# First norm and projections behind the first record places, attributes asked for at the top, a first part of 96 columns

## The chip, the cores and the metric

The kernel runs on one core of a Trainium2 chip. The core has five engines with a queue of their own each: PE (TensorE, matrix products and transposes), DVE (VectorE), ACT (ScalarE), POOL (GpSimd) and SP (SyncE, which here only issues DMAs); they meet through semaphores. The metric is the device time of one execution in microseconds (us), taken as the median of several runs. Lower is better.

## What is computed

Four layers of a graph network over one graph of 3125 nodes with 64 features and 100,000 edges, which are sorted by their destination; edge attributes have 64 features. Each layer takes the rectified norm of `x` and adds its result to `x`.

```python
edge_index = jnp.stack([src, dst])
edge_index_t = jnp.stack([src, dst], axis=1)
h = jnp.maximum(_layernorm(x, axis=-1), 0.0)
x = x + _L0_gnn_ref(h, edge_index_t, ...)               # attention over both directions of each edge, softmax by node
h = jnp.maximum(_layernorm(x, axis=-1), 0.0)
x = x + _L1_gnn_ref(h, edge_attr_64, ..., edge_index)   # means of neighbours and of edge attributes
h = jnp.maximum(_layernorm(x, axis=-1), 0.0)
x = x + _L2_gnn_ref(h, src, dst, ...)
h = jnp.maximum(_layernorm(x, axis=-1), 0.0)
x = x + _L3_gnn_ref(h, edge_index, ...)                 # attention with eight heads
return x

# in layer 0
ngl = (node_attr @ Wl.T).reshape(N, H, DH)
ngr = (node_attr @ Wr.T).reshape(N, H, DH)
gl, gr = ngl[src], ngr[dst]
score = (att * jax.nn.leaky_relu(gl + gr, SLOPE)).sum(-1)
# in layer 1
nbr_r = jax.ops.segment_sum(h_r, dst, num_segments=n) * inv_deg     # h_r: the edge attributes
```

The change concerns the front of the kernel alone: the first norm, the two projections of layer 0 (`Wl`, `Wr`), and the sorting of the edge attributes by destination, from which layer 1 later takes `nbr_r`.

## The kernel before

The program is written out engine by engine in five blocks; each engine runs its own list in order, and waits (`wait_ge`) on semaphores that others raise (`then_inc`). There is no scheduler: the order in the code is the order on the engine.

Nodes lie as 25 chunks of 128 (`NC` = 25 buckets, `P` = 128 partitions). The edges lie as 128 rows of `EC` = 784 columns. Two things have to happen to each edge before the layers can use it.

*Records.* An edge's attributes and its node's place within the chunk are copied to a record in DRAM (`rec`), in groups sorted by destination chunk. Which record an edge goes to is its *place*. DVE counts the edges of each bucket (line 1030, 25 counts over 784 columns), PE sums the counts (lines 1914 to 1922), DVE makes small tables of them (one of them is `ltab`, the last group of each bucket) and then works out the places, `places(a, e)`, for the columns `a` to `e` (lines 1055 to 1070): for each of the 25 buckets a mask (1059), a predicated copy (1061) and a running sum (1063). It does so in two parts: columns 0 to `EC1` first, then the rest. `EC1` is `SG1` x 16, with `SG1` = 13 that is 208 columns. Each part ends by raising `rows`.

The scattering is a pipeline of three engines over 98 groups of `GT` = 8 columns, in two buffers (q = 0, 1). ACT's `stage(i, q)` waits until the buffer's scatters have landed (`scat0`, `scat1`), issues a DMA for eight columns of attributes (line 876, 256 KB) and copies the columns' places into the buffer (877, 878). POOL's `scatter_recs` waits for the attributes and the copies, does a tiny operation on `pdum` that holds it in order (line 736, `hold`), and issues eight indirect DMAs (743), one a column. ACT waits for `rows` 1 before its first stage and for `rows` 2 before stage `SG1`. Before its first hold POOL also waits for the blank-fill DMAs.

*Fills.* SP fills the record memory with blanks: one DMA of 7200 KB early (line 545), then, once `ltab` is there (wait in 547 to 550), 25 of 288 KB for the last groups (554). Behind these come the zero fills of `own0` (13.8 MB) and `own3` (lines 557, 558).

*The norm and the projections.* Before the counts, DVE computes the first norm (`norm(Hn, X)`, lines 994 to 1005) with a square root on ACT (854). PE transposes its result (1875), ACT copies the seven turned parts (848), and PE multiplies by `Wl` (1885). DVE takes that product (`GL`, line 1083) after the second part of the places, and then PE does the same with `Wr`. The weights are turned by PE (1862) and copied by ACT (862, 864) ahead of all this.

Later in the program DVE counts degrees and sorts (lines 1098 to 1439). Then comes the first attention (54 blocks): POOL gathers 32 rows of a table per block with indirect DMAs (786) into one of four buffers, and DVE takes the gathered rows from line 1507 on. In its first eight blocks DVE also finishes the last sort, piece by piece.

The first lines of ACT's list in the code, and POOL's start:

```python
sqrt_()                                   # waits for the norm's variance
act.wait_ge(S["wtp"], 1)                  # the turned weights
...
transposed(D, TH)
act.wait_ge(S["rows"], 1)
...
gp.wait_ge(S["blank"], 3)                 # POOL
gp.wait_ge(S["fill"], 16 * (1 + NC))
```

Of the kernel before, what the change touches and what calls it, by code (L numbers as in the profile page):

```python
# [31 lines left out]
GT = 8  # L32
# [5 lines left out]
NTS = NT + NC * GT  # L38
FULL = E // (GT * P)
SG = EC // (2 * GT)  # L40
SG1 = 13
EC1 = SG1 * 2 * GT
REC = 72
EPS, SLOPE = 1e-5, 0.2
# [45 lines left out]
def build(nc, t, out):  # L90
# [3 lines left out]
    with ctx:  # L94
# [274 lines left out]
        def after(eng, which, val):  # L369

            if not (isinstance(val, int) and val <= 0):
                eng.wait_ge(which, val)
# [466 lines left out]
        def _(act):  # L839
# [3 lines left out]
            def transposed(K, dst=None, frm=pt, part=range(-(-NC // 4))):  # L843
                for b in part:
                    m = min(4, NC - 4 * b) * P
                    act.wait_ge(S["tp"], ntc[0] + 1)
                    bank = (ntc[0] % 2) * 512
                    A.copy((T if dst is None else dst)[0:K, b * 512:b * 512 + m], frm[0:K, bank:bank + m]).then_inc(S["tc"], 1)
                    ntc[0] += 1

            def sqrt_():
                nln[0] += 1
                act.wait_ge(S["lnv"], nln[0])
                A.activation(st[:, 2, :], st[:, 1, :], ACT.Sqrt).then_inc(S["lns"], 1)

            def ff_up(n0, func, K, b1, part=range(8)):
                for g in part:
                    act.wait_ge(S["up"], n0 + g + 1)
                    A.activation(T2[0:K, g * 400:(g + 1) * 400], (pu, accw)[g % 2][0:K, 0:400], func, bias=b1[:]).then_inc(S["upc"], 1)
            sqrt_()  # L860
            act.wait_ge(S["wtp"], 1)
            A.copy(WT[0:D, :, :], pt[0:D, 0:5 * D].rearrange("p (k d) -> p k d", d=D)).then_inc(S["wtc"], 1)
            for k in (2, 4):
                A.copy(WT[D:2 * D, k, :], pt[D:2 * D, k * D:(k + 1) * D]).then_inc(S["wtc"], 1)
            transposed(D, TH)

            act.wait_ge(S["rows"], 1)

            def stage(i, q):
                after(act, S[f"scat{q}"], i * 16 * GT)  # L870
                c = bass.ds((i * 2 + q) * GT, GT)
                if isinstance(i, int) and i == SG - 1 and q == 1:
                    nc.scalar.dma_start(recst[:, q, 0:EF % GT, 0:D], attr_v[:, EF - EF % GT:EF, :]).then_inc(S[f"attr{q}"], 16)
                    nc.scalar.dma_start(recst[0:EX, q, EF % GT:EF % GT + 1, 0:D], attr_x).then_inc(S[f"attr{q}"], 16)
                else:
                    nc.scalar.dma_start(recst[:, q, :, 0:D], attr_v[:, c, :]).then_inc(S[f"attr{q}"], 16)
                nc.scalar.copy(recst[:, q, :, D:D + 1], lof[0][:, c].unsqueeze(2)).then_inc(S["recst"], 1)  # L877
                nc.scalar.copy(rowst[:, q, :], rowidx[:, c]).then_inc(S["recst"], 1)
            for q in range(2):
                stage(0, q)  # L880
            with act.Fori(1, SG1) as i:
                for q in range(2):
                    stage(i, q)
# [90 lines left out]
        def _(v):  # L974
# [3 lines left out]
            def link(ins):  # L978
                n[0] += 1
                ins.then_inc(S["v"], 1)  # L980
                v.wait_ge(S["v"], n[0])
# [37 lines left out]
            for l in range(2):  # L1019
# [3 lines left out]
                link(V.tensor_scalar(key_i[l], key_i[l], 7, None, ALU.logical_shift_right))  # L1023
                link(V.tensor_copy(bkf[l], key_i[l]))
                empty(bkf[l], 31.0)
            v.wait_ge(S["xin"], 32)
            norm(Hn[:], X[:])
            V.memset(vdum[:, 0:1], 0.0).then_inc(S["ev"], 1)
            for b in range(NC):
                V.tensor_scalar(mask[b % 2], bkf[0], float(b), 0.0, ALU.is_equal, ALU.add, accum_out=cnt[:, b:b + 1]).then_inc(S["cnt"], 1)  # L1030
                v.wait_ge(S["cnt"], b + 1)
# [40 lines left out]
            places(0, EC1)  # L1072
            V.tensor_copy(rowidx[:, 0:EC1], slot[0][:, 0:EC1]).then_inc(S["rows"], 1)
            link(V.tensor_tensor(off[:], off[:], cnt1[:], ALU.add))
            places(EC1, EC)
            link(V.tensor_copy(rowidx[:, EC1:EC], slot[0][:, EC1:EC]))
            v.wait_ge(S["pix"], 2)
# [779 lines left out]
        def _(pe):  # L1857
# [10 lines left out]
            def transposes(src, K, into=pt, part=range(-(-NC // 4))):  # L1868

                for b in part:  # L1870
                    if ntp[0] >= 2:
                        pe.wait_ge(S["tc"], ntp[0] - 1)
                    bank = (ntp[0] % 2) * 512
                    for j in range(min(4, NC - 4 * b)):
                        last = nc.tensor.transpose(into[0:K, bank + j * P:bank + (j + 1) * P], src[:, 4 * b + j, :], ident[:])
                    last.then_inc(S["tp"], 1)
                    ntp[0] += 1

            def product(parts, width):

                pe.wait_ge(S["tc"], ntp[0])
                for c in range(NC):
                    o = acc[:, c * width:(c + 1) * width]
                    for n, (TL, K, R) in enumerate(parts):
                        last = nc.tensor.matmul(o, TL[0:K, c * P:(c + 1) * P], R, start=n == 0, stop=n == len(parts) - 1)
                last.then_inc(S["lin"], 1)
# [19 lines left out]
            def zero_accw():  # L1906
                nc.tensor.matmul(accw[:, :], zrow[0:1, 0:P], zrow[0:1, :], start=True, stop=True, skip_group_check=True)

            pe.wait_ge(S["ev"], 1)
            transposes(Hn[:], D)  # L1910
            product([(TH, D, WT[0:D, 0, :])], D)
            pe.wait_ge(S["cnt"], NC)
            pe.wait_ge(S["const"], 5)
            nc.tensor.matmul(pu[0:NC, 0:1], cnt[:], ones[0:EP, 0:1], start=True, stop=True).then_inc(S["tot"], 1)
# [6 lines left out]
            pe.wait_ge(S["tcol"], 2)  # L1921
            nc.tensor.matmul(accw[0:1, 0:NG], ones[0:NC, 0:1], gmat, start=True, stop=True).then_inc(S["tot"], 1)

            pe.wait_ge(S["ev"], 2)
            product([(TH, D, WT[0:D, 1, :])], D)
            pe.wait_ge(S["ctab"], 1)
# [228 lines left out]
```

## Time and profile before

| | us |
|---|---|
| median of three runs | 5727.56 |
| lowest and highest of them | 5723.52, 5728.93 |
| span of the profiled execution (first to last instruction) | 5715.9 |
| busy in it: DVE | 4017.7 (70%) |
| busy: POOL | 3584.8 (63%) |
| busy: PE | 2493.8 (44%) |
| busy: ACT | 1267.7 (22%) |

The span is measured within the execution; the time of a run has some us around it. The trace gives no other time of the profiled execution, so its span stands beside the median. Shares of busy time are averages over stages: here the interest is the first 250 us, the place near 1300 us where the first attention begins, and how far the first attention is bound by POOL.

### The profile page before, as it was taken

What the parts mean: (1) busy time and instruction counts of PE and PEld (TensorE: products, weight loads), DVE (VectorE), ACT (ScalarE), POOL (GpSimd) and SP (SyncE); (2) the same over time, 40 slices, a digit from 0 to 9 for tenths busy, and PEclk for the clock granted to TensorE, in tenths of its full rate; (3) what the DMA queues carried; (4) which work ended last, traced back from release to release, by engine and by line L of the source; (5) the groups of instructions that cost most, each with busy time, mean ns of one, the idle gap of its engine ahead of it and who ended that gap; (6) DMA issues with size and microseconds to landing.
All of it is one profiled execution on the core that took longest, in us unless ns stands there. A gap on an engine that the chain in (4) does not pass through costs nothing.

```text
span 5715.9 us, 52243 instructions
## 1 busy us (share of the span) xinstructions
PE 2493.8 (44%) x13082; PEld 1693.4 (30%) x13082; DVE 4017.7 (70%) x7011; ACT 1267.7 (22%) x4428; POOL 3584.8 (63%) x3760
## 2 busy tenths in 40 slices
PE   1796101102221333333233355467652776777744
PEld 0571000001121222323232345345541332323323
DVE  9778888887875777878787786343342667767656
ACT  0000000000000111111111111000002777777741
POOL 2777777777777777777777774200006777777730
PEclk6555555555555555555555555799886888888876
DMA  6212121212222233333333332357531232323320
GB/s 243 57 54 57 48 56 48 75 33 60 52 65 58 67 80 85 78 80 79 80 79 81 85 87 58 118 157 218 169 110 29 82 85 76 91 76 83 83 88 25
DMA packets 392355, 476.99 MB, mean 83 GB/s; under 512 B 216403, under 2 KB 252309, under 8 KB 384966
## 3 DMA queue, kind: packets, MB, share of 16 engines
q1 hardware_dynamic: 136550, 279.94, 15.0%
q0 software_dynamic: 114832, 133.36, 11.5%
q10 hardware_dynamic: 140752, 61.28, 3.8%
q8 instruction: 74, 1.21, 0.1%
q14 instruction: 147, 1.20, 0.1%
HBM read 295.04 MB, written 179.24 MB: 83 GB/s over the span
## 4 chain that ended last, share of the span: by engine, by line
POOL 51%; issue 21%; DVE 15%; PE 6%; DMA 6%; DVEq 0%; ACT 0%; POOLq 0%; SPq 0%; ACTq 0%
POOL arena L786 36%; POOL rec_dram L743 12%; DVE OHX L1485 2%; DMA oh<-mt_dram 2%; DVE arena L1682 2%; PE acc L2077 1%; PE acc L2061 1%; DMA V<-in_edge_attr_dram 1%; DMA rec_dram<-V,rowst 1%; POOL own_dram L763 1%; DVE oh L1495 1%; DVE V L1527 1%; DVE arena L1507 1%; DVE arena L1511 1%; DVE sc L1512 1%
## 5 line engine op out<-in xcount | busy, mean ns | idle before, releaser
L786 POOL DMA_INDIRECT arena<-tab_dram,jst x2592 | 2519.5, 972 | 778.3 <-issue 775.0
L743 POOL DMA_INDIRECT rec_dram<-V,rowst x784 | 836.8, 1067 | 232.0 <-issue 222.7
L736 POOL TENSOR_TENSOR pdum<-pdum 128x1 f32<-128x1 f32 x197 | 53.2, 270 | 934.8 <-DVE arena L1710 683.9
L2012 PE MATMUL pw<-OHX 128*128 128x128 bf16 x1632 | 209.8, 309 | 787.3 <-DVE OHX L1485 786.0
L2020 PE MATMUL acc<-arena,oh 128*128 128x64 f32 x1952 | 424.3, 418 | 253.0 <-DVE oh L1495 253.0
L2020 PEld LDWEIGHTS acc<-arena,oh 128*128 128x128 f32 x1952 | 414.4, 328 | 267.4 <-issue 267.4
L958 ACT ACTIVATE arena<-arena,ew 128x64 f32<-128x64 f32 x1728 | 417.8, 333 | 34.4 <-PE acc L2096 34.4
L958 ACT ACTIVATE OHX<-arena,ew 128x64 f32<-128x64 f32 x1728 | 418.1, 333 | 2.5
L2096 PE MATMUL acc<-OHX,ident 128*128 128x512 f32 x432 | 254.5, 755 | 371.7 <-ACT OHX L958 371.7
L2012 PEld LDWEIGHTS pw<-OHX 128*128 128x128 bf16 x1632 | 156.2, 140 | 838.4 <-DVE OHX L1485 838.4
L1507 DVE TENSOR_TENSOR arena<-arena,pt 128x1024 f32<-128x1024 f32 x108 | 131.8, 1221 | 379.3 <-DMA arena<-tab_dram,jst 377.1
L907 ACT ACTIVATE arena<-dc 128x476 f32<-128x476 f32 x54 | 57.2, 1059 | 955.9 <-DVE dc L1476 955.9
L877 ACT COPY V<-arena 128x8 f32 (+1 forms) x98 | 20.1, 205 | 1123.2 <-DMA rec_dram<-V,rowst 1051.7
L1959 PE MATMUL acc<-ident,oh 128*128 128x128 f32 x224 | 55.1, 427 | 487.8 <-DVE vdum L1285 487.8
L2096 PEld LDWEIGHTS acc<-OHX,ident 128*128 128x128 f32 x432 | 104.1, 249 | 521.4 <-issue 521.4
L1485 DVE TENSOR_TENSOR OHX<-pt,OHX 128x2048 bf16<-128x2048 bf16 x204 | 249.5, 1223 | 5.9
L1682 DVE TENSOR_TENSOR arena<-arena,acc 128x192 f32 x360 | 127.8, 355 | 168.3 <-PE acc L2077 134.5
L1273 DVE TENSOR_TENSOR oh<-oh 128x256 f32<-128x256 f32 x528 | 227.8, 431 | 25.0 <-DVE oh L1273 0.5
L2077 PE MATMUL acc<-V,oh 128*128 x1440 | 199.6, 257 | 95.7 <-DVE arena L1682 88.0
L1108 DVE TENSOR_TENSOR OHX<-pt,arena 128x364 bf16<-128x364 bf16 x336 | 178.9, 532 | 64.2 <-PE pt L1935 18.5
L1535 DVE TENSOR_REDUCE pt<-V 128x272 f32<-128x1088 f32 x108 | 220.2, 2039 | 3.7
L2061 PE MATMUL acc<-V,oh 128*128 128x192 bf16 x1875 | 174.8, 251 | 93.1 <-DMA oh<-mt_dram 54.3
(538 smaller groups left out, 6030.3 us busy)
## 6 DMA issues: line engine op xcount, KB each, us to landing
oh<-mt_dram SPq DMA_DIRECT2D x90, 512.0 KB, 3.6
arena<-tab_dram,jst POOLq DMA_INDIRECT x2592, 2.5
arena<-rec_dram SPq DMA_DIRECT2D x122, 288.0 KB, 3.6
mt_dram<-oh ACTq DMA_DIRECT2D x272, 128.0 KB, 1.7
oh<-mt_dram SPq DMA_DIRECT2D x75, 416.0 KB, 4.1
oh<-mt_dram SPq DMA_DIRECT2D x75, 384.0 KB, 4.0
rows_dram<-V SPq DMA_DIRECT2D x27, 1056.0 KB, 4.0
rows_dram<-arena SPq DMA_DIRECT2D x27, 1056.0 KB
```

The costliest lines, as they stand in the source:

```text
L743: gp.indirect_dma_start(rec[:, :], bass.IndirectOffsetOnAxis(ap=rowst[:, q, k:k + 1], axis=0), recst[:, q, k, :], None).then_inc(S[f"scat{ ...
L786: gp.indirect_dma_start(hd.G[:, a.r, j, :], None, table[:, :], row_of(jst[:, a.r, j:j + 1])).then_inc(S[f"{x}g{a.r}"], 16)
L958: last = A.activation(V3r[vslot[f]][:, (k * H3 + h) * D:(k * H3 + h + 1) * D], G3[:, a.r, t, 0:D], ACT.Copy, scale=ew[:, a.q, t * H3 + h:t ...
L1273: V.tensor_tensor(o[r], a[r], b[r], op).then_inc(S["v"], 1)
L1485: V.tensor_tensor(paired(mones[c.slot].rearrange("p o t n -> p (o t) n")), iota_pairs(2 * GT, P), SD[:, bass.ds(c.u * (4 * GT), 4 * GT)].r ...
L1535: ins = V.tensor_reduce(part.rearrange("p (x f) -> p f x", f=RB), V0[:, :, 2 * k:2 * k + 2].rearrange("p (f k) h e -> p f (h e) k", k=RK), ...
L1682: V.tensor_tensor(o, o, group_sum(g), ALU.add).then_inc(S["cadd"], 1)
L2012: last = nc.tensor.matmul(unit_bank(c.slot)[:, k // 2 * P:(k // 2 + 1) * P], mones[c.slot][:, 0, k, :], mones[c.slot][:, 1, k, :], start=k ...
L2020: last = nc.tensor.matmul(o, roh[:, c.q, k, :], RG[:, c.r, k, 0:D], start=False, stop=True, skip_group_check=True)
L2061: last = nc.tensor.matmul(group_sum(a.t // 2), mring[:, a.t % 4, k, :], hsp[:, j * (3 * D):(j + 1) * (3 * D)], start=j == 0, stop=j == NC ...
L2077: last = nc.tensor.matmul(group_sum(g), mring[:, slot, g * 4 + k, :], hsp[:, bass.ds(rows[g * 4 + k] * (3 * D), 3 * D)], start=k == 0, sto ...
L2096: last = nc.tensor.matmul(row_bank(2 * f + k // RK), ident[:], V3r[vslot[f]][:, k * 512:(k + 1) * 512], start=k % RK == 0, stop=k % RK == ...
```

## The change

Three things are edited, on three engines. SP's and POOL's lists stay as they are.

```diff
--- before.py
+++ after.py
@@ -38,7 +38,7 @@
 NTS = NT + NC * GT
 FULL = E // (GT * P)
 SG = EC // (2 * GT)
-SG1 = 13
+SG1 = 6
 EC1 = SG1 * 2 * GT
 REC = 72
 EPS, SLOPE = 1e-5, 0.2
@@ -857,27 +857,37 @@
                 for g in part:
                     act.wait_ge(S["up"], n0 + g + 1)
                     A.activation(T2[0:K, g * 400:(g + 1) * 400], (pu, accw)[g % 2][0:K, 0:400], func, bias=b1[:]).then_inc(S["upc"], 1)
-            sqrt_()
-            act.wait_ge(S["wtp"], 1)
-            A.copy(WT[0:D, :, :], pt[0:D, 0:5 * D].rearrange("p (k d) -> p k d", d=D)).then_inc(S["wtc"], 1)
-            for k in (2, 4):
-                A.copy(WT[D:2 * D, k, :], pt[D:2 * D, k * D:(k + 1) * D]).then_inc(S["wtc"], 1)
-            transposed(D, TH)
-
-            act.wait_ge(S["rows"], 1)
-
-            def stage(i, q):
-                after(act, S[f"scat{q}"], i * 16 * GT)
+            def attributes(i, q):
+
                 c = bass.ds((i * 2 + q) * GT, GT)
                 if isinstance(i, int) and i == SG - 1 and q == 1:
                     nc.scalar.dma_start(recst[:, q, 0:EF % GT, 0:D], attr_v[:, EF - EF % GT:EF, :]).then_inc(S[f"attr{q}"], 16)
                     nc.scalar.dma_start(recst[0:EX, q, EF % GT:EF % GT + 1, 0:D], attr_x).then_inc(S[f"attr{q}"], 16)
                 else:
                     nc.scalar.dma_start(recst[:, q, :, 0:D], attr_v[:, c, :]).then_inc(S[f"attr{q}"], 16)
+
+            def places_of(i, q):
+
+                c = bass.ds((i * 2 + q) * GT, GT)
                 nc.scalar.copy(recst[:, q, :, D:D + 1], lof[0][:, c].unsqueeze(2)).then_inc(S["recst"], 1)
                 nc.scalar.copy(rowst[:, q, :], rowidx[:, c]).then_inc(S["recst"], 1)
+
+            def stage(i, q):
+
+                act.wait_ge(S[f"scat{q}"], i * 16 * GT)
+                attributes(i, q)
+                places_of(i, q)
             for q in range(2):
-                stage(0, q)
+                attributes(0, q)
+            act.wait_ge(S["wtp"], 1)
+            A.copy(WT[0:D, :, :], pt[0:D, 0:5 * D].rearrange("p (k d) -> p k d", d=D)).then_inc(S["wtc"], 1)
+            for k in (2, 4):
+                A.copy(WT[D:2 * D, k, :], pt[D:2 * D, k * D:(k + 1) * D]).then_inc(S["wtc"], 1)
+            act.wait_ge(S["rows"], 1)
+            for q in range(2):
+                places_of(0, q)
+            sqrt_()
+            transposed(D, TH)
             with act.Fori(1, SG1) as i:
                 for q in range(2):
                     stage(i, q)
@@ -1023,9 +1033,6 @@
                 link(V.tensor_scalar(key_i[l], key_i[l], 7, None, ALU.logical_shift_right))
                 link(V.tensor_copy(bkf[l], key_i[l]))
                 empty(bkf[l], 31.0)
-            v.wait_ge(S["xin"], 32)
-            norm(Hn[:], X[:])
-            V.memset(vdum[:, 0:1], 0.0).then_inc(S["ev"], 1)
             for b in range(NC):
                 V.tensor_scalar(mask[b % 2], bkf[0], float(b), 0.0, ALU.is_equal, ALU.add, accum_out=cnt[:, b:b + 1]).then_inc(S["cnt"], 1)
                 v.wait_ge(S["cnt"], b + 1)
@@ -1072,6 +1079,9 @@
             places(0, EC1)
             V.tensor_copy(rowidx[:, 0:EC1], slot[0][:, 0:EC1]).then_inc(S["rows"], 1)
             link(V.tensor_tensor(off[:], off[:], cnt1[:], ALU.add))
+            v.wait_ge(S["xin"], 32)
+            norm(Hn[:], X[:])
+            V.memset(vdum[:, 0:1], 0.0).then_inc(S["ev"], 1)
             places(EC1, EC)
             link(V.tensor_copy(rowidx[:, EC1:EC], slot[0][:, EC1:EC]))
             v.wait_ge(S["pix"], 2)
@@ -1906,9 +1916,6 @@
             def zero_accw():
                 nc.tensor.matmul(accw[:, :], zrow[0:1, 0:P], zrow[0:1, :], start=True, stop=True, skip_group_check=True)
 
-            pe.wait_ge(S["ev"], 1)
-            transposes(Hn[:], D)
-            product([(TH, D, WT[0:D, 0, :])], D)
             pe.wait_ge(S["cnt"], NC)
             pe.wait_ge(S["const"], 5)
             nc.tensor.matmul(pu[0:NC, 0:1], cnt[:], ones[0:EP, 0:1], start=True, stop=True).then_inc(S["tot"], 1)
@@ -1921,6 +1928,9 @@
             pe.wait_ge(S["tcol"], 2)
             nc.tensor.matmul(accw[0:1, 0:NG], ones[0:NC, 0:1], gmat, start=True, stop=True).then_inc(S["tot"], 1)
 
+            pe.wait_ge(S["ev"], 1)
+            transposes(Hn[:], D)
+            product([(TH, D, WT[0:D, 0, :])], D)
             pe.wait_ge(S["ev"], 2)
             product([(TH, D, WT[0:D, 1, :])], D)
             pe.wait_ge(S["ctab"], 1)
```

On ACT, the list before: the square root of the norm stands first, and the first load of attributes (written `V<-in_edge_attr_dram`) stands behind the turned parts of the norm (848) and the wait for the places (`s_rows`).

```order
L854 ACT_TABLE_LOAD
L854 ACTIVATE st<-st 128x25 [waits s_lnv]
L862 COPY WT<-pt 64x320 [waits s_wtp]
L864 COPY WT<-pt 64x64 x2
L848 COPY oh<-pt 64x512 [waits s_tp] x6
L848 COPY oh<-pt 64x128 [waits s_tp]
L876 DMA V<-in_edge_attr_dram 128x8x64 [waits s_rows]
L877 COPY V<-arena 128x8
L878 COPY rowst<-arena 128x8
L876 DMA V<-in_edge_attr_dram 128x8x64
```

Nothing of the attributes is asked for here before the norm is turned and the places are there. The list of the changed kernel (its lines have numbers of their own: 867 is the load, 872 and 873 the copies of places, 883 and 885 the turned weights):

```order
L867 DMA V<-in_edge_attr_dram 128x8x64 x2
L883 ACT_TABLE_LOAD
L883 COPY WT<-pt 64x320 [waits s_wtp]
L885 COPY WT<-pt 64x64 x2
L872 COPY V<-arena 128x8 [waits s_rows]
L873 COPY rowst<-arena 128x8
L872 COPY V<-arena 128x8
L873 COPY rowst<-arena 128x8
L854 ACT_TABLE_LOAD
L854 ACTIVATE st<-st 128x25 [waits s_lnv]
L848 COPY oh<-pt 64x512 [waits s_tp] x6
L848 COPY oh<-pt 64x128 [waits s_tp]
```

The two loads now stand first, and the square root and the seven copies stand between the first two groups' places and the loop over the other groups, which begins right behind these rows with a wait for `s_scat0`. There is a second load of an activation table.

On PE, around the first sums of the counts (`pw<-ones,cnt`), before:

```order
L1862 MATMUL pt<-ident,OHX 128x64
L1875 MATMUL pt<-ident,Hn 64x128 [waits s_ev,s_wtc]
L1875 MATMUL pt<-ident,Hn 64x128 x7
...
L1885 MATMUL acc<-WT,oh 128x64 [waits s_tc]
L1885 MATMUL acc<-WT,oh 128x64 x24
L1914 MATMUL pw<-ones,cnt 25x1 [waits s_const,s_cnt]
L1916 MATMUL pw<-tcol,triinc 25x1 [waits s_tcol]
```

The norm's transposes and its first product stand ahead of the sums. PE in the changed kernel (1885 transposes, 1895 products, 1921 to 1929 the sums):

```order
L1872 MATMUL pt<-ident,OHX 128x64
L1921 MATMUL pw<-ones,cnt 25x1 [waits s_const,s_cnt,s_wtc]
L1923 MATMUL pw<-tcol,triinc 25x1 [waits s_tcol]
...
L1929 MATMUL pw<-arena,ones 1x122 [waits s_tcol]
L1885 MATMUL pt<-ident,Hn 64x128 [waits s_ev]
L1885 MATMUL pt<-ident,Hn 64x128 x7
...
L1895 MATMUL acc<-WT,oh 128x64 [waits s_tc]
L1895 MATMUL acc<-WT,oh 128x64 x24
L1895 MATMUL acc<-WT,oh 128x64 [waits s_tc,s_ev]
```

Transposes and first product moved behind the sums; the second product now follows the first, with its own wait.

On DVE, from the end of the key work on (the first row is the norm's first), before:

```order
L994 TENSOR_REDUCE st<-X 128x25 [waits s_xin,s_v]
L995 TENSOR_SCALAR st<-st 128x25 [waits s_v]
L996 TENSOR_TENSOR arena<-X,st 128x1600 [waits s_v]
...
L1005 TENSOR_SCALAR Hn<-arena 128x1600 [waits s_v]
L1028 MEMSET vdum 1x1 [waits s_v]
L1030 TENSOR_SCALAR arena,cnt<-arena 128x784
...
L1051 TENSOR_SCALAR ctab<-pw 1x122 [waits s_tot]
L1055 MEMSET arena 128x208
...
L1073 CAST arena<-arena 128x208 [waits s_v]
L1074 TENSOR_TENSOR off<-off,cnt 128x25
L1055 MEMSET arena 128x576 [waits s_v]
```

The counts begin with the row of 128x784, the places with the `MEMSET` of 128x208, the second part with that of 128x576. In the changed kernel:

```order
L1037 TENSOR_SCALAR arena,cnt<-arena 128x784 [waits s_v]
...
L1058 TENSOR_SCALAR ctab<-pw 1x122 [waits s_tot]
L1062 MEMSET arena 128x96
...
L1080 CAST arena<-arena 128x96 [waits s_v]
L1081 TENSOR_TENSOR off<-off,cnt 128x25
L1004 TENSOR_REDUCE st<-X 128x25 [waits s_xin,s_v]
L1005 TENSOR_SCALAR st<-st 128x25 [waits s_v]
L1006 TENSOR_TENSOR arena<-X,st 128x1600 [waits s_v]
...
L1015 TENSOR_SCALAR Hn<-arena 128x1600 [waits s_v]
L1084 MEMSET vdum 1x1 [waits s_v]
L1062 MEMSET arena 128x688
```

The counts stand first, the norm stands between the two parts, and these are of 96 and 688 columns.

## Rows read from the trace of the kernel before

**Rows 1.** The page's head and its chain, shares of the span by engine.

```profile
span 5715.9 us, 52243 instructions
...
POOL 51%; issue 21%; DVE 15%; PE 6%; DMA 6%; DVEq 0%; ACT 0%; POOLq 0%; SPq 0%; ACTq 0%
```

**Rows 2.** POOL's timeline: start, us, line, names, count, [idle before, releaser].

```profile
108.99 0.95 POOL L736 TENSOR_TENSOR pdum<-pdum 128x1 f32<-128x1 f32 x1 [103.17 <-issue]
...
121.66 0.61 POOL L736 TENSOR_TENSOR pdum<-pdum 128x1 f32<-128x1 f32 x1
...
133.98 0.63 POOL L736 TENSOR_TENSOR pdum<-pdum 128x1 f32<-128x1 f32 x1
...
203.86 0.21 POOL L736 TENSOR_TENSOR pdum<-pdum 128x1 f32<-128x1 f32 x1
...
214.07 0.20 POOL L736 TENSOR_TENSOR pdum<-pdum 128x1 f32<-128x1 f32 x1
```

**Rows 3.** DVE's timeline, same columns, from 14 to 104 us.

```profile
14.72 1.82 DVE L994 TENSOR_REDUCE st<-X 128x25 f32<-128x1600 f32 x1
...
26.07 0.96 DVE L1030 TENSOR_SCALAR_CACHE_REDUCE arena<-arena 128x784 f32<-128x784 f32 x1
...
58.43 0.37 DVE L1059 TENSOR_SCALAR_CACHE_REDUCE arena<-arena 128x208 f32<-128x208 f32 x1
...
59.95 0.37 DVE L1059 TENSOR_SCALAR_CACHE_REDUCE arena<-arena 128x208 f32<-128x208 f32 x1
...
97.38 0.27 DVE L1073 CAST arena<-arena 128x208 uint32<-128x208 f32 x1
...
100.75 0.75 DVE L1059 TENSOR_SCALAR_CACHE_REDUCE arena<-arena 128x576 f32<-128x576 f32 x1
...
103.83 0.75 DVE L1059 TENSOR_SCALAR_CACHE_REDUCE arena<-arena 128x576 f32<-128x576 f32 x1
```

**Rows 4.** ACT's timeline; ACTq is its issuing of DMAs.

```profile
97.68 0.46 ACTq L876 DMA_DIRECT2D V<-in_edge_attr_dram  x1
...
125.87 0.39 ACTq L876 DMA_DIRECT2D V<-in_edge_attr_dram  x1
```

**Rows 5.** SP's timeline: blank fills (x25), then a zero fill behind another.

```profile
56.53 23.55 SPq L554 DMA_DIRECT2D rec_dram<-V  x25
...
80.92 32.25 SPq L558 DMA_DIRECT2D own_dram<-arena  x1
```

**Rows 6.** The view of line 554, the 25 blank fills.

```profile
DMA to landing us min/median/max: 2.1/2.7/3.5
```

**Rows 7.** The chain in order of time: start, us, what.

```profile
477.21 2.89 DMA V<-in_edge_attr_dram
```

**Rows 8.** Windows of 10 and 2 us; last: granted PE clock, DMA share, GB/s.

```profile
100.00:110.00 10.00, 0.00 (x0) 0.00 (x0) 9.65 (x14) 0.00 (x0) 0.95 (x1) 0.50 1.07 385
124.00:126.00 2.00, 0.00 (x0) 0.00 (x0) 1.97 (x2) 0.00 (x0) 1.70 (x2) 0.50 0.33 105
```

**Rows 9.** POOL's waits, 1324 to 3487: us in total, times, longest.

```profile
POOL arena L786 <- issue: 509.1, 1697, 0.3
```

**Rows 10.** DVE's timeline at the first attention block.

```profile
1339.38 2.48 DVE L1507 TENSOR_TENSOR arena<-arena,pt 128x1024 f32<-128x1024 f32 x2 [12.05 <-DMA arena<-tab_dram,jst]
```

**Rows 11.** DVE's waits, 1324 to 1720, and below from 1720 to 3330.

```profile
DVE arena L1507 <- DMA arena<-tab_dram,jst: 48.9, 8, 12.7
...
DVE arena L1507 <- DMA arena<-tab_dram,jst: 328.2, 39, 27.9
```

**Rows 12.** PE's timeline: the first norm's transposes.

```profile
33.73 5.61 PE L1875 MATMUL pt<-ident,Hn 128*64 128x128 f32 x25 [0.85 <-ACT WT L864]
```

**Rows 13.** Waits of SP's queue, 0 to 130 us.

```profile
SPq L548 <- DMA rec_dram<-V: 26.2, 1, 26.2
SPq L550 <- DVE ltab L1046: 5.4, 1, 5.4
```

**Rows 14.** DVE's groups by form, 0 to 184 us: busy us, mean ns.

```profile
L1063 DVE TENSOR_TENSOR_SCAN arena<-arena,off 128x576 f32<-128x576 f32 x25 | 35.5, 1419 | 0.9
```

## The prediction

> **What bounds the kernel now.** Read first the page's chain: POOL carries 51% of the work that ended last, and "issue", 21%, is mostly the 0.3 us between two of its indirect DMAs [rows 1]. So the front counts only through the moment at which POOL starts its 784 record scatters, and whether what it wins there lives to the end. In POOL's timeline the first record hold starts at 108.99 us after 103.17 us of idleness; from there its eights of scatters follow one another [rows 2].
>
> What ends that idleness? The constants, the first record places, the 26 blank-fill DMAs and the attributes must all be in. DVE finishes the places at 97.38 + 0.27 = 97.65 [rows 3]; ACT, which waited for them, issues the first attribute load at 97.68 [rows 4]. The 25 blank fills that wait for DVE's table are issued by 56.53 + 23.55 = 80.1 and land 2.7 later, by 82.8 [rows 5, 6]. So the load ends the wait. It takes from 97.68 to 108.99, 11.3 us, against 2.89 for a later one [rows 7], because the zero fill holds the DMA engines at a share of 1.07 and 385 GB/s; at 124 to 126 the share is down to 0.33 [rows 8].
>
> Does an earlier POOL help the end? From 1324 to 3487 POOL's gathers wait for nothing but their issue gaps [rows 9]. DVE reaches its first attention block at 1339.38 - 12.05 = 1327.3 and waits 12.05 us for the gather [rows 10]; through the first ten blocks (1324 to 1720) it waits so for 48.9 us in eight stops, and for 328.2 in the next 39 [rows 11]. POOL is the bound there, and a DVE that stays where it is can follow some 49 us of lead by block nine.
>
> **The change part by part.**
>
> *The norm behind the places.* The bucket counts start where the norm did, 14.72 and not 26.07: 11.35 earlier [rows 3]. DVE's sum stays; the norm comes back between the two parts of the places. PE has turned the weights by 33.73 [rows 12] and is wanted for the first total at about 40 (25 counts of 1.0 behind 14.72).
>
> *96 columns, not 208.* One bucket takes 1.52 us at 208 columns (58.43 to 59.95) and 3.08 at 576 (100.75 to 103.83) [rows 3]: 4.24 ns a column. So 112 columns fewer save 0.47 us in each of 25 buckets, 11.9, and about 0.5 in the copies behind. The first places end at 97.65 - 11.35 - 12.4 = 73.9, ready for POOL near 75. The second part takes the 112 columns back, so DVE's later work starts when it did.
>
> *Attributes at the top.* Two loads of 256 KB are issued before anything else on ACT and land some 65 us before use. Beside the loads of the keys they cost between nothing and twice 2.89 us [rows 7]. I take nothing: DVE has memsets to do then, and the next paragraph shows 2 us to spare.
>
> *What holds POOL next.* The blank fill. SP starts it after two waits, 26.2 us on the big fill and then 5.4 on DVE's table [rows 13]. The table comes 11.35 earlier, but only those 5.4 can be won: last landing 82.8 - 5.4 = 77.4, later than the places. The hold starts at 77.4, **31.6 us earlier**, and 2.4 us of the shorter first part buy nothing.
>
> *A new wait on ACT.* Behind the copies of the first two groups, ACT has now a second table load, the square root and seven copies of transposes before it may ask for the third group's attributes. The norm runs from 73.9 to 85.6. Its 25 transposes took 5.61 us [rows 12]; the granted clock is 0.50 by then, the 1.2 GHz level [rows 8], so 6 to 11, and I take 8: ACT is free near 94.5. The load also needs the first eight scatters landed: issued by 77.4 + 12.3 = 89.7, and before, ACT went on 125.87 - 121.66 = 4.2 us after such an end [rows 2, 4]: 94. Asked for at 94.5, with the fills 5.4 earlier and the engines full until about 118, it takes 11.3 again: 106. POOL is ready at 77.4 + 24.6 = 102. A stall of **4 us**; bounds 0 (a load of 2.89) and 7 (transposes of 11). The fourth group's load ends with the fill, behind twelve us of scatters.
>
> *What early work of POOL is worth.* The lead left, 31.6 - 4 = 27.6 us, is spent while DVE computes places. Beside those, eight scatters take 12.32 us (121.66 to 133.98), and 10.21 later (203.86 to 214.07) [rows 2]. All of DVE's work behind 109 lies beside POOL before and after, so the lead is 27.6 / 12.32 = 2.24 eights, worth 2.24 x 10.21 = **22.9 us** at the end. Bounds: 31.6 without stall and loss; 20.4 with a stall of 7 and the loss, (31.6 - 7) x 10.21 / 12.32.
>
> *Not on the path.* The second places, 25 buckets of 3.08 + 0.47 and 6 us of copies, end at 85.6 + 95 = 181, while ACT needs them for the thirteenth group, at 77.4 + 4 + 12 x 12.3 = 229. The first product is wanted behind them.
>
> **Sum.** The profiled execution spans 5715.9; the median of the three runs, 5727.56, lies 11.7 above, which I leave as it is: 5727.6 - 22.9 = 5704.7. These runs lie within 5.4 us, and 0.2% (11.5 us) is about what a measurement can tell from no change.
>
> **The rivals.**
>
> - *POOL is shut out by DVE.* The added stretch is nearly all DVE work with two inputs (norm, scans, predicated copies). The scan takes 1.419 us [rows 14], 46% of a bucket of 3.08. Were POOL to lose that share of the added stretch, 27.6 x 0.54 = 14.9 us would be left: 5712.7. Against it: 12.32 beside 10.21 is a loss of 17%.
>
> The Trainium skill, "SBUF — State Buffer", section "SBUF: two separate sides", has the rule for this: DVE and GpSimd share one pair of ports under an exclusive lock, and a DVE operation with two SBUF inputs shuts out a GpSimd operation that reads SBUF for the whole instruction. By the rule the sum is 5712.7, by the rows 5704.7; the trace shows a loss, but a smaller one.
>
> - *DVE cannot follow.* It reaches block 0 at 1327.3 whatever POOL does. If its waits in the later blocks were not slack, only 12.05 us would come through: 5715.5. Against it: 36.8 us more of waits for gathers by block nine [rows 11].
> - *It starts no earlier.* Were a fill what POOL waited for at 108.99, nothing would move: 5727.6. Against it: landings 2.7 after issue [rows 6].
> - *POOL is held by the zero fill, slower.* SP needed 32.25 us to issue one DMA behind the zero fill [rows 5]. POOL now starts scattering when that fill starts. If its queue filled in the same way, it would stand until the fill has drained near 118 and end its first eight at 130, not 121.66: 8.6 us late, at 10.21 / 12.32 a loss of 7.1, 5734.7. It decides from a hold beyond 109. Against it: at a share of 1.07 the first eight took 12.67 from hold to hold (108.99 to 121.66), hardly more than the next [rows 2, 8].
>
> **How the numbers follow.** Forecast 0.76 (20.4 to 31.6 us); shut out 0.08; DVE cannot follow 0.06, half of it within 0.2%; no earlier start 0.06; held 0.04. Faster: 0.76 + 0.08 + 0.03 = 0.87; same 0.09; slower 0.04. The range goes from 5727.6 - 31.6 = 5696, less 1 for the spread of the runs, to DVE's case, 5715.5, plus 1: it holds three cases, 0.90 less what lies beyond their edges, and leaves out the last two.
>
> **What would show it.** First record hold at 77 to 78, released by a fill; ACT's first places near 74; a gap of about 4 us before the third group and none after it; eights of 12.3 us until 181; no wait for places at the thirteenth group. DVE's wait at block 0 gone, and some 23 us less of its waits through block nine; the first gather near 1270, and everything behind it as much earlier. It is wrong if the early eights take well over 12.3 us, if the hold starts at 75 or after 80, if DVE comes to block 0 after 1328, or if POOL waits for DVE within the first ten blocks.

## The result, and the profile after

The changed kernel takes 5718.03 us (median of 20 runs, 5706.64 to 5726.32), the kernel before on the same chips 5727.76 (20 runs): a ratio of 0.998, 95% interval 0.9974 to 0.9987. It is faster by 9.7 us, where 22.9 were forecast; 5718.0 lies 1.5 us above the range. Its profiled execution is the fastest of the 20 (5706.64), so rows below give order and lengths, and kernels are compared by their medians.

The page of the changed kernel, its head and its chain by engine, to be read beside [rows 1]:

```profile
span 5704.9 us, 52243 instructions
...
POOL 52%; issue 19%; DVE 14%; DMA 7%; PE 6%; SPq 1%; DVEq 0%; ACT 0%; POOLq 0%; ACTq 0%
```

The span is 11.0 us shorter and POOL carries the end as before. Its timeline, the holds ahead of the eights (start, us, line, [idle before and what ended it]); it answers to [rows 2]:

```profile
76.41 1.54 POOL L736 TENSOR_TENSOR pdum<-pdum 128x1 f32<-128x1 f32 x1 [70.58 <-DMA rec_dram<-V]
91.44 0.85 POOL L736 TENSOR_TENSOR pdum<-pdum 128x1 f32<-128x1 f32 x1
109.68 0.40 POOL L736 TENSOR_TENSOR pdum<-pdum 128x1 f32<-128x1 f32 x1 [4.03 <-DMA V<-in_edge_attr_dram]
123.45 0.85 POOL L736 TENSOR_TENSOR pdum<-pdum 128x1 f32<-128x1 f32 x1
137.66 0.86 POOL L736 TENSOR_TENSOR pdum<-pdum 128x1 f32<-128x1 f32 x1
151.89 0.85 POOL L736 TENSOR_TENSOR pdum<-pdum 128x1 f32<-128x1 f32 x1
...
190.91 0.20 POOL L736 TENSOR_TENSOR pdum<-pdum 128x1 f32<-128x1 f32 x1
201.12 0.20 POOL L736 TENSOR_TENSOR pdum<-pdum 128x1 f32<-128x1 f32 x1
...
231.75 0.21 POOL L736 TENSOR_TENSOR pdum<-pdum 128x1 f32<-128x1 f32 x1
```

The start is as forecast, 76.41, released by a fill, 32.6 us ahead of 108.99. So is the stall, 4.03. But an eight beside the second places takes 14.21 to 14.23 us (123.45 to 137.66 to 151.89) and not 12.32. At the ninth hold 203.86 - 190.91 = 12.95 us of lead are left; behind it an eight takes 10.21 in both kernels and the lead stays.

Where it arrives: DVE at the first attention block and its waits for gathers, 1324 to 1720 and below 1720 to 3330 (us, times, longest), beside [rows 10, 11]:

```profile
1327.49 2.48 DVE L1517 TENSOR_TENSOR arena<-arena,pt 128x1024 f32<-128x1024 f32 x2 [0.72 <-DMA arena<-tab_dram,jst]
...
DVE arena L1517 <- DMA arena<-tab_dram,jst: 37.7, 8, 13.5
...
DVE arena L1517 <- DMA arena<-tab_dram,jst: 328.1, 39, 27.9
```

The wait at block 0 falls from 12.05 to 0.72, the sum from 48.9 to 37.7, which is 11.2 us, as the span is 11.0 shorter. What POOL still led by at 200 us came through. The loss sits ahead of that, between 76 and 191 us.

**Two engines in step.** POOL's list is unchanged; what differs beside it is the length of a bucket. In the changed kernel, DVE's predicated copy and scan from 126 us on, and POOL's scatters of the same time:

```profile
126.22 1.65 DVE L1070 TENSOR_TENSOR_SCAN arena<-arena,off 128x688 f32<-128x688 f32 x1
127.91 0.87 DVE L1066 TENSOR_SCALAR_CACHE_REDUCE arena<-arena 128x688 f32<-128x688 f32 x1
...
128.82 0.92 DVE L1068 COPY_PREDICATED arena<-arena 128x688 f32<-128x688 uint32 x1
129.78 1.65 DVE L1070 TENSOR_TENSOR_SCAN arena<-arena,off 128x688 f32<-128x688 f32 x1
```

```profile
127.29 1.35 POOL L743 DMA_INDIRECT rec_dram<-V,rowst  x1 [0.30 <-issue]
128.94 1.61 POOL L743 DMA_INDIRECT rec_dram<-V,rowst  x1 [0.30 <-issue]
130.85 1.35 POOL L743 DMA_INDIRECT rec_dram<-V,rowst  x1 [0.30 <-issue]
```

The scan ends at 127.87, the scatter beside it at 128.64: 0.77 later. The predicated copy ends at 129.74, the next scatter at 130.55: 0.81 later. So it goes on, 0.77 behind a scan and 0.80 behind a copy. A bucket of 3.56 us (126.22 to 129.78) holds one of each, and two scatters pass, one behind each; eight take four buckets, 14.2. The last 0.8 us of a scatter run on beside whatever DVE does next: the one that ends at 130.55 does so inside the scan that began at 129.78. What is held is something earlier in it; the rows don't show which part. The kernel before had the same in its trace, unread, at 576 columns:

```profile
123.95 1.42 DVE L1063 TENSOR_TENSOR_SCAN arena<-arena,off 128x576 f32<-128x576 f32 x1
...
126.20 0.80 DVE L1061 COPY_PREDICATED arena<-arena 128x576 f32<-128x576 uint32 x1
```

```profile
125.02 1.12 POOL L743 DMA_INDIRECT rec_dram<-V,rowst  x1 [0.30 <-issue]
126.45 1.35 POOL L743 DMA_INDIRECT rec_dram<-V,rowst  x1 [0.30 <-issue]
```

125.37 to 126.14 is 0.77, 127.00 to 127.80 is 0.80. The 12.32 of [rows 2] was four buckets of 3.08 [rows 3], and no pace of POOL's own.

### The profile page after: what moved, and what is told of

Read it like the earlier page. It is cut to its first block, busy times and chain, and to the rows that moved or that the text cites. A ratio compares the mean times of both kernels' runs of the same rounds, so it can differ in the third digit from the quotient of the medians.

```text
span 5704.9 us, 52243 instructions
## 1 busy us (share of the span) xinstructions
PE 2488.8 (44%) x13082; PEld 1692.8 (30%) x13082; DVE 4017.1 (70%) x7011; ACT 1268.6 (22%) x4429; POOL 3603.5 (63%) x3760
## 4 chain that ended last, share of the span: by engine, by line
POOL 52%; issue 19%; DVE 14%; DMA 7%; PE 6%; SPq 1%; DVEq 0%; ACT 0%; POOLq 0%; ACTq 0%
POOL arena L786 37%; POOL rec_dram L743 12%; DMA oh<-mt_dram 2%; DVE arena L1692 2%; DVE OHX L1495 2%; PE acc L2087 1%; DMA V<-in_edge_attr_dram 1%; PE acc L2071 1%; DMA rec_dram<-V,rowst 1%; POOL own_dram L763 1%; PE acc L2030 1%; POOL arena L816 1%; POOL pdum L736 1%; DVE oh L1505 1%; DVE V L1537 1%
## 5 line engine op out<-in xcount | busy, mean ns | idle before, releaser
L743 POOL DMA_INDIRECT rec_dram<-V,rowst x784 | 848.4, 1082 | 232.0 <-issue 223.5
```

Source lines behind the costliest of these rows:

```text
L743: gp.indirect_dma_start(rec[:, :], bass.IndirectOffsetOnAxis(ap=rowst[:, q, k:k + 1], axis=0), recst[:, q, k, :], None).then_inc(S[f"scat{ ...
```

## The theories

**A, in step.** While DVE runs an operation with two inputs in SBUF (the scan with its ones and its mask, the predicated copy with its mask and its places), POOL's scatter is held, and ends 0.8 us behind it. A bucket has two such operations, so two scatters pass in each. Then the number that passes beside the second places is about 50 for 25 buckets, whatever a bucket's width. **B, the zero fill.** It runs beside the same eights and slows POOL. **C, the prediction's.** The eights have a pace of their own, 12.3 us, and a later or earlier start is worth its time times 10.21 / 12.32.

## The experiments

Times are medians; the ratios are to the kernel before on the same chip, with 95% intervals. The table gathers them; leads are the kernel before's thirteenth hold, at 244.69, less that of each kernel, in the profiled execution; "eight" is the usual one beside the second places, "stall" the wait ahead of the third group.

| kernel | first hold | stall | eight | lead | time, us | ratio |
|---|---|---|---|---|---|---|
| changed | 76.4 | 4.0 | 14.2 | 12.9 | 5718.0 | 0.998 (0.9974 to 0.9987) |
| first_part_208 | 86.8 | 5.9 | 12.35 | 11.3 | 5712.9 | 0.9981 (0.9972 to 0.9990) |
| attributes_alone | 98.2 | 4.3 | 12.3 | 4.8 | 5718.4 | 0.9991 (0.9982 to 1.0) |
| zero_fill_in_pieces | 75.3 | none | 14.2 | 17.4 | 5711.3 | 0.9974 (0.9965 to 0.9983) |
| ones_from_psum | 75.4 | 8.3 | 10.7 | 28.4 | 5698.4 | 0.9956 (0.9942 to 0.9969) |
| places_in_psum | 75.4 | 8.8 | 10.2 | 32.9 | 5695.7 | 0.9949 (0.9936 to 0.9962) |
| psum_ones_and_pieces | 75.4 | none | 10.7 | 37.1 | 5692.1 | 0.9945 (0.9931 to 0.9959) |
| places_in_psum_and_pieces | 74.7 | none | 10.2 | 42.6 | 5682.3 | 0.993 (0.9917 to 0.9943) |
| pieces_psum_first_part_208 | 87.1 | none | 10.2 | 30.2 | 5695.5 | 0.9951 (0.9937 to 0.9964) |
| before_places_in_psum | 109.3 | none | 10.2 | 10.7 | 5709.7 | 0.9976 (0.9967 to 0.9985) |

The kernel before took 5727.76 beside the first line, 5724.78 beside the second, third, fourth and fifth lines, 5721.39 beside the sixth to eighth and 5721.84 beside the last two. Over the ten kernels the leads add up to 228 us and the gains against these to 200: what POOL leads by at 245 us is worth about nine tenths of itself at the end, on the average; in the single kernels it is 0.75 to 1.3.

### first_part_208: the changed kernel with the old split

```diff
-SG1 = 6
+SG1 = 13
```

> The changed kernel with one part undone: the first part of the places has 208 columns again, so the second has 576. Theory A: beside the places POOL gets two scatters into each of DVE's 25 buckets, whatever their length, so its eights last four buckets: 12.3 us here and 14.2 in the changed kernel. Then POOL starts some 11 us later (near 87) but loses nothing by it: its lead over the kernel before, from 200 us on, is 12 to 15 us, and the time is that of the changed kernel within 4 us, some 5716. Theory C, that of the prediction (the pace beside places does not hang on the columns): the start 11 us later costs 9 us, the lead is about 4 us, 5724. Theory B (the zero fill slows the scatters): eights of 14.2 us until the fill ends and the same pace as in the changed kernel behind it.

POOL starts 10.4 us later than in the changed kernel, and the lead is 1.6 us smaller; the two times can't be told apart. The eights are back at 12.35 with the bucket of 576 columns. C has the 10.4 us worth 8.6; it is out. The change's third part, by itself, is worth 1.6 us of lead and nothing that the times show: an earlier start bought with longer buckets.

### attributes_alone: the kernel before with its first two loads at the top of ACT

```diff
+for q in range(2):
+    attributes(0, q)
 sqrt_()
 ...
 stage(i, q)   # the load left out where i is 0
```

> The kernel before with one part of the change alone: the first two loads of attributes stand at the top of ACT's list; norm and 208 columns as before. Both theories let POOL start near 98.5, 10.4 us earlier, and beside places of 576 columns both give 12.3 us an eight; a stall of 0 to 4 us before the third group. Lead from 200 us on: 5 to 9 us, 5719 to 5723. If the loads cost the start of the kernel anything, DVE's counts begin later than 14.7 before the norm.

The first hold comes 10.8 us earlier, the 11.3 that the load took beside the zero fill [rows 4, 8]. A stall of 4.3 comes behind it, and 4.8 us of lead are left, 6.4 in the time, with an interval that reaches a ratio of 1.0. The stall belongs to the earlier start, not to the norm's new place on ACT: here the norm runs ahead.

### zero_fill_in_pieces: the zero fill of own0 in 18 pieces of 768 KB, each behind two more groups of scatters

```diff
-sp.dma_start(own0..., ZF...)
+for k in range(18):
+    sp.wait_ge(S["scat0"], (k + 1) * 16 * GT)
+    sp.dma_start(own0z[:, 3 * k:3 * k + 3, :], ZF...)
```

> The changed kernel, with the zero fill of 13.8 MB cut into 18 pieces of 768 KB, each issued by SP when two more groups of records have been scattered. Theory B: without the fill the eights fall from 14.2 to 12.3 us or less and the stall before the third group goes, a lead of 22 us or more, 5707. Theory A: eights beside the places stay at 14.2 us; only the stall of 4 us (three quarters of it) and what the first two eights lose come back, a lead of 16 to 18 us, 5713.

The pieces are issued from 89.3 to 467.8 us, and the fills behind own0 in SP's list come later still. POOL's holds with the fill out of the way:

```profile
102.16 0.86 POOL L739 TENSOR_TENSOR pdum<-pdum 128x1 f32<-128x1 f32 x1
116.40 0.85 POOL L739 TENSOR_TENSOR pdum<-pdum 128x1 f32<-128x1 f32 x1
130.62 0.85 POOL L739 TENSOR_TENSOR pdum<-pdum 128x1 f32<-128x1 f32 x1
```

The stall is gone, and 4.5 us more of the lead are left. The eights take 14.2 as with the fill. B is out as the cause of the pace; the fill makes the stall. Not all that came back is the stall's: the first hold, 1.2 us earlier, slips in ahead of the norm's operation at 76.07 that the changed kernel's hold waits out, and the first eight takes 12.76 and not 15.03. By the third hold POOL is 7.5 us ahead of the changed kernel, by the ninth 4.5: beside the buckets 3.0 go again, as A says of any earlier start.

### ones_from_psum: the scan's ones taken from PSUM, one SBUF input left

```diff
-V.tensor_tensor_scan(pos[b % 2][:, a:e], sone[:, a:e], here, ...)
+V.tensor_tensor_scan(pos[b % 2][:, a:e], sone_ps[:, a:e], here, ...)   # sone_ps in pw, set to 1 once
```

> The changed kernel, and the column of ones that the running sum multiplies by is read from PSUM instead of SBUF, so the scan has one SBUF input instead of two. Theory A with the port as its cause (a DVE operation with two SBUF inputs holds POOL's scatters off): eights beside the places fall from 14.2 toward 10.2 to 12 us, the lead from 200 us on grows from 13 to 20 or 28, 5700 to 5708. If the scan is not what holds POOL, or the number of SBUF inputs is not what counts, eights stay at 14.2 and the time at 5718. Theory B: no change, 5718.

One operand's memory is changed, and the lead goes from 12.9 to 28.4 us. DVE's timeline, and POOL's at the start of an eight:

```profile
129.92 0.92 DVE L1070 COPY_PREDICATED arena<-arena 128x688 f32<-128x688 uint32 x1
130.88 1.65 DVE L1072 TENSOR_TENSOR_SCAN arena<-pw,off,arena 128x688 f32<-128x688 f32 x1
```

```profile
130.21 1.46 POOL L743 DMA_INDIRECT rec_dram<-V,rowst  x1 [0.16 <-issue]
131.97 0.95 POOL L743 DMA_INDIRECT rec_dram<-V,rowst  x1 [0.31 <-issue]
```

The scan takes 1.65 us as before, so DVE is no faster; POOL is: the scatter at 131.97 starts inside a scan and takes 0.95. The eights are 10.7 (129.85 to 140.53) and not the 10.2 of an idle DVE, because the predicated copy still holds one scatter in eight: that of 130.21 takes 1.46 and ends 0.83 behind the copy.

### places_in_psum: scan and predicated copy both freed

```diff
-V.copy_predicated(slot[0][:, a:e], last.bitcast(U), pos[(b - 1) % 2][:, a:e])
+V.copy_predicated(slot[0][:, a:e], last.bitcast(U), pos_ps[:, a:e])
-V.tensor_tensor_scan(pos[b % 2][:, a:e], sone[:, a:e], here, ...)
+V.tensor_tensor_scan(pos_ps[:, a:e], one_ps.to_broadcast(...), here, ...)   # one column of pw
```

> The changed kernel with the buckets' positions kept in PSUM: the scan writes them there and takes its ones from one PSUM column spread over the width, and the predicated copy reads its positions from PSUM, so neither has two inputs in SBUF beside its mask. Theory A (VectorE's two-input SBUF work holds the scatters to two per bucket, 14.2 us an eight): with the scan alone freed the eights were 10.7 us; if the predicated copy (0.92 us a bucket) also held them, they fall to between 10.0 (the eights with an idle VectorE) and 10.5, and the lead over before from 200 us grows from 28.4 to between 29 and 33 us. If the scan alone was the cause, eights 10.7 and lead 28.4 as with the ones in PSUM alone. Theory B (the zero fill sets the pace): 14.2, lead 12.9. Median by A 5693 to 5700.

The scan now writes its places to PSUM too, since the copy takes them from there. DVE's timeline, and POOL's over one eight:

```profile
122.11 0.92 DVE L1070 COPY_PREDICATED arena<-arena,pw 128x688 f32<-128x688 uint32 x1
123.07 1.66 DVE L1072 TENSOR_TENSOR_SCAN pw<-pw,off,arena 128x688 f32<-128x688 f32 x1
```

```profile
117.85 0.20 POOL L736 TENSOR_TENSOR pdum<-pdum 128x1 f32<-128x1 f32 x1
...
122.02 0.96 POOL L743 DMA_INDIRECT rec_dram<-V,rowst  x1 [0.30 <-issue]
123.28 0.95 POOL L743 DMA_INDIRECT rec_dram<-V,rowst  x1 [0.30 <-issue]
...
128.04 0.21 POOL L736 TENSOR_TENSOR pdum<-pdum 128x1 f32<-128x1 f32 x1
```

Beside the second places every scatter takes 0.95 to 0.98 but the last, 1.30, which meets the next work, and the eight takes 10.19. DVE's operations have their old lengths, 0.92 and 1.66. The faster POOL meets the third group's load sooner, so the stall grows to 8.8.

### first_part_32: a second part of 752 columns

```diff
-SG1 = 6
+SG1 = 2
```

> The changed kernel with a first part of 32 columns and a second of 752, to tell two forms of theory A apart. In step (two scatters pass per bucket, whatever its length): a bucket of 752 columns takes about 3.08 + (752-576)*(3.56-3.08)/112 = 3.83 us, so an eight beside the second places takes 4 x 3.83 = 15.3 us. By share (VectorE's two-input time alone shuts POOL out, and the rest of the bucket passes scatters at the free pace): with a share of scan time in the bucket that hardly changes between 576 and 752 columns, the eights stay near 12.3 to 12.6, not explained by 14.2 at 688. By the fixed pace of the prediction, 12.3. Only its first four groups have rows before the second part is done, so its own time says nothing on the change.

DVE's bucket, and POOL's scatters beside it:

```profile
113.64 0.99 DVE L1068 COPY_PREDICATED arena<-arena 128x752 f32<-128x752 uint32 x1
114.66 1.78 DVE L1070 TENSOR_TENSOR_SCAN arena<-arena,off 128x752 f32<-128x752 f32 x1
...
118.49 1.78 DVE L1070 TENSOR_TENSOR_SCAN arena<-arena,off 128x752 f32<-128x752 f32 x1
```

```profile
113.69 1.73 POOL L743 DMA_INDIRECT rec_dram<-V,rowst  x1 [0.30 <-issue]
115.73 1.48 POOL L743 DMA_INDIRECT rec_dram<-V,rowst  x1 [0.30 <-issue]
117.52 1.74 POOL L743 DMA_INDIRECT rec_dram<-V,rowst  x1 [0.30 <-issue]
```

114.66 to 118.49 is a bucket of 3.83 us, and 113.69 to 117.52, two scatters on, is 3.83 too: 15.3 an eight, as in step, against the 12.3 to 12.6 of a share. The second eight, from the hold at 90.44 to 105.74, where POOL begins to wait for the third group, took 15.30. The scan ends at 116.44 and the scatter at 117.21, 0.77 later again. (Its single time, 5744.8, holds a wait of 45 us for the second places.)

### The two losses apart and together

psum_ones_and_pieces and places_in_psum_and_pieces join the two edits above; no diff of their own.

> The changed kernel with the scan's ones in PSUM and the zero fill in 18 pieces behind the first scatters. If the two losses are separate (the scan's second SBUF input costs some 15 us of lead, the stall behind the zero fill some 4.5), they add: eights 10.7, no step above 14.3 at the third group, lead from 200 us 28.4 + 4.5 = 33 us, median about 5694. If the faster POOL meets something else first (VectorE's buckets at 3.56 us for two scatters' worth of slots, or the second places), the lead stays near 28 to 30 and the median near 5698.

> As places_in_psum, with the zero fill in 18 pieces. Adding: lead from 200 us between 33 and 37 us, median 5690 to 5695. If VectorE or the rows of the second part bind instead, as psum_ones_and_pieces.

Both stalls go and the leads add: 28.4 + 8.3 makes 36.7 against 37.1 measured, 32.9 + 8.8 makes 41.7 against 42.6. The last is the fastest kernel of the study, 5682.3, 39 us below the kernel before. Its first holds:

```profile
74.73 0.19 POOL L739 TENSOR_TENSOR pdum<-pdum 128x1 f32<-128x1 f32 x1 [68.90 <-ACT V L875]
88.33 0.20 POOL L739 TENSOR_TENSOR pdum<-pdum 128x1 f32<-128x1 f32 x1
98.55 0.20 POOL L739 TENSOR_TENSOR pdum<-pdum 128x1 f32<-128x1 f32 x1
```

### before_places_in_psum, pieces_psum_first_part_208: the change with POOL freed

The first is the kernel before with the edit of places_in_psum; the second is the fastest kernel with `SG1 = 13`.

> The kernel before, with only the positions of the buckets moved to PSUM (the ones a PSUM column), nothing of the change. Theory A (two-input SBUF work of VectorE holds POOL to two scatters per bucket): the eights beside its second places fall from 12.33 to about 10.2 us, six of them, so a lead over before of 6 x 2.1 = 12.6 us from 200 us, without any earlier start; median 5709 to 5715. Then the changed kernel's worth with POOL freed on both sides is 32.9 (places_in_psum) - 12.6 = 20.3 us at 200 us, near what the prediction gave for the changed kernel, against 12.9 as it ran. If VectorE's ops merely move (the places end later) and POOL then waits for its rows, the lead is under 5 us.

> The kernel with the positions in PSUM and the zero fill in pieces (lead 42.6 us), with the first part at 208 columns again. Theory A: with POOL free of VectorE's buckets nothing gives the later start back, so the 10.4 us by which the first hold starts later are lost whole: lead 42.6 - 10.4 = 32 us from 200 us, median 5690 to 5696, against 5682. In the changed kernel the same 10.4 us cost 1.6. If the start is repaid here too (a wait further on for the second places), the lead stays at 40 or over and the median at 5682 to 5685.

Freed alone, without any earlier start, the kernel before gains 10.7 us of lead and 12.1 of time: about what the whole change brought, 12.9 and 9.7, and the two intervals overlap. With POOL freed on both sides, the change is worth 32.9 - 10.7 = 22.2 us of lead at 245 us; of time, 25.7 - 12.1 = 13.6, with intervals of some 7 and 5 us to either side, so whether all of the lead arrives stays open. And the first part at 208 columns, which cost the changed kernel 1.6 us of lead, costs 42.6 - 30.2 = 12.4 here, the whole of its later start (87.1 against 74.7). That the same edit costs 12.4 or 1.6, by whether POOL waits for DVE's buckets, is what A says and C can't.

## Why the prediction failed

**The bound and the way through** were right. POOL is the bound in the first attention, DVE reached block 0 where it had (1327.49 - 0.72 = 1326.8 against 1327.3), and it followed: its waits shrank by what POOL led.

**The start** was right: forecast 77.4 from the blank fill, measured 76.41, released by it; ACT's first places at 73.90.

**The stall** was sized right, 4.03 for 4, by luck. ACT was forecast free near 94.5 behind slow transposes, but these took 5.06 us and not 8, at a granted clock of 1.00 where the prediction had 0.50, and ACT then waited for the first eight scatters to land. PE's timeline, then ACT's:

```profile
85.47 5.06 PE L1885 MATMUL pt<-ident,Hn 128*64 128x128 f32 x25 [40.04 <-DVE vdum L1084]
```

```profile
97.11 0.39 ACTq L867 DMA_DIRECT2D V<-in_edge_attr_dram  x1
97.62 0.20 ACT L872 COPY V<-arena 128x8 f32 x1 [6.64 <-DMA rec_dram<-V,rowst]
```

The load was asked for 2.6 us later than forecast and took 12.6 us, not 11.3; POOL was ready at 105.65, not 102, having been slowed as well. The errors cancel.

**"Beside those, eight scatters take 12.32 us"** is the step that failed. It took a pace from a stretch in which POOL was held by DVE's buckets of 576 columns, in a change that makes those buckets longer. The loss in pace was put at 27.6 - 22.9 = 4.7 us. It was 32.6 - 4.0 - 12.9 = 15.7: 2.4 in the first eight beside the norm (91.44 - 76.41 = 15.03, against 12.67; a start 1.2 us earlier has 12.76, so this part hangs on which operation the hold meets), the rest in the eights behind it, most of them at 14.2. So 22.9 + 1.0 (earlier start) - 11.0 = 12.9, the lead measured. "The second part takes the 112 columns back, so DVE's later work starts when it did" was true of DVE and overlooked POOL. The prediction's own sign of being wrong, early eights well over 12.3 us, is what came. The count says it directly. Scatters from 70 to 180 us, in windows of line 743 (busy us, count, granted clock, DMA share, GB/s), before and then changed:

```profile
70.00:180.00 110.00, 53.41 (x47) 0.50 0.58 207
```

```profile
70.00:180.00 110.00, 76.43 (x57) 0.62 0.55 190
```

POOL worked from 33 us earlier on and issued ten scatters more, at 10.21 / 8 each 12.8 us. About 50 can pass beside 25 buckets, in whatever time: between the first scan of the second places and the end of their last copy, 43 scatters end in the kernel before, 48 in the changed one, and 49 in zero_fill_in_pieces, where POOL is there from the first bucket on and meets no stall.

**The rival "POOL is shut out by DVE"**, given 0.08, had the mechanism and nearly the size (14.9 us, against 12.9 of lead). It was set aside because the trace's loss, 17%, was smaller than the scan's share of a bucket, 46%. That comparison was the error: POOL doesn't lose a share, it gets one scatter in behind each two-input operation, two a bucket. Two free scatters take 2 x 1.26 = 2.52 us, so a bucket of 3.08 costs POOL 0.56 and one of 3.56 1.04: what is added to a bucket is POOL's loss whole.

The Trainium skill, "SBUF — State Buffer", section "SBUF: two separate sides", says that whichever of the two engines starts first "gets the pair for the whole instruction; the other fully blocks". The traces agree as far as DVE's side goes: scatters end 0.77 and 0.80 us behind the ends of scan and copy, at 576, 688 and 752 columns. They show next to no loss for DVE, though scatters often run when its operation starts: the scan takes 1.65 or 1.66 with POOL blocked or free, and the longest delay in the rows read here is 0.04 (the norm's operation at 76.07 takes 1.86 in zero_fill_in_pieces, 1.82 in the changed kernel). Beside this rule the prediction had put a share of time.

**The last 3 us**, from 12.9 of lead to 9.7 of time, are not settled. In the profiled execution the lead is 11.7 through the first attention and 9.5 at the last hold; in others it moves in the later layers too, from 10.9 to 3.0 in before_places_in_psum and from 37.5 to 39.9 in places_in_psum_and_pieces, and no run here was made to tell why.

## What to carry to other kernels

A duration read beside another engine's work is a price only while that work keeps its shape; before using it in a sum, see whether starts and ends of the two engines stand at a fixed distance, as 0.77 us here. Where they do, count how many fit into one step of the other engine, and look for the operand that ties them: one constant moved from SBUF to PSUM brought 15.5 us of lead on top of the 12.9 of the whole reordering. And an earlier start that is paid for with a longer tail beside the same engine can be worth nothing: change the tie first, then the order, which was worth 22.2 us of lead once the tie was gone.

## What the runs showed of the hardware

- A scatter by indirect DMA on POOL takes 0.96 us beside scan and predicated copy with one SBUF input, 1.35 to 1.61 beside the same with two, at 688 columns; the tiny hold takes 0.20 against 0.85, and 1.54 beside the norm. One input in PSUM frees it, and costs DVE nothing that the rows show.
- Two inputs are not all that holds a scatter. In the kernel before, behind the places, DVE casts four pieces with one SBUF input each, at 1.0 us for 1568 columns (the scan needs 1.65 for 688), and two scatters beside them take 1.72 and 1.42:

```profile
182.48 4.01 DVE L1098 CAST arena<-arena 128x1568 bf16<-128x1568 f32 x4
```

```profile
183.88 1.72 POOL L743 DMA_INDIRECT rec_dram<-V,rowst  x1 [0.31 <-issue]
185.91 1.42 POOL L743 DMA_INDIRECT rec_dram<-V,rowst  x1 [0.30 <-issue]
```

- With the scan freed and the predicated copy not, an eight takes 10.7; with both, 10.2. The copy of 0.92 us alone costs POOL 0.5 us an eight.
- A load of 256 KB beside the zero fill lands 12.6 us after its issue (97.11 to the hold at 109.68), 11.3 before. Starting POOL earlier moved a load into the fill that had lain behind it.
- PE's transposes ran faster than the 0.50 of granted clock assumed, for they met 1.00 (from 85.4 to 90.6 us), as those of the kernel before had (33 to 40 us). The windows of the changed kernel, last the granted clock, the DMA share and GB/s:

```profile
76.00:86.00 10.00, 0.53 (x3) 0.45 (x4) 9.35 (x10) 0.22 (x1) 8.20 (x6) 1.00 1.03 379
86.00:100.00 14.00, 11.46 (x74) 9.48 (x72) 13.58 (x17) 3.93 (x9) 11.69 (x10) 0.84 1.02 357
100.00:110.00 10.00, 0.00 (x0) 0.00 (x0) 9.72 (x12) 0.00 (x0) 5.06 (x5) 0.50 1.07 386
```

The transposes came after 40.04 us of idleness and met the upper level, 2.4 GHz, at 76 to 86; behind them PE worked on with its 50 products, and by 96 to 98 us the granted clock had fallen to 0.50, the level of 1.2 GHz, where it still is at 100 to 110 with PE idle.
